# VectorE in place of ScalarE for the high fp16 parts of the third and fourth block

### Which function is being tuned?

```python
def attn(x, W_attn, W_k2, W_proj):          # x is already normalised; 2 x 2048 x 256, 16 heads of 16
    q, k = heads(x @ W_attn); v = heads(x)
    y = softmax(causal(q @ k.T * scale)) @ v
    e = v[1:] - y[:-1]
    k2 = heads(x[:-1] @ W_k2)
    qa = -leaky_relu(-q[1:] * scale, 0.02)
    ka = sigmoid(0.02 * k2 * scale)
    y2 = tril(qa @ ka.T) @ e
    return merge(y) @ W_proj + merge(shift(y2)) @ W_proj

x = x + layernorm(attn(layernorm(x)))
x = x + layernorm(ffn(layernorm(x)))        # ffn: (silu(x @ wg) * (x @ wu)) @ wd, int weights / 127
```

### What does the change do?

For blocks 2 and 3 (counted from 0), ScalarE skips steps X, S, K and V, and VectorE makes the high part itself, just ahead of the low part that it has made before too. Blocks 0 and 1 stay as they were.

```diff
 (ScalarE)
                         if name == "X":
                             n, k = args
+                            if n >= 2:
+                                continue
                             step_up(act, name, *args)
                             if n:
                                 nc.scalar.copy(xparts[:, k, 0], bank).then_inc(xt_hi, 1)
...
                             n, s = args if name == "S" else (NQ, 2 * args[0] + K)
+                            if n >= 2:
+                                continue
                             step_up(act, name, *args)
                             at_least(act, stored[s], 2 * 16 * n)
                             act.wait_ge(scale_ready, 3)
...
                         elif name == "V":
+                            continue
                             m, = args
                             act.wait_ge(qa_ready, m + 1)
                             act.wait_ge(stored[2 * m + Q], 2 * 16 * NQ)
 (VectorE, split)
                     else:
                         src, done, use = taken(name, *args)
 
+                    if n >= 2:
+                        dve.wait_ge(stored[s], 2 * 16 * n)
+                        if name == "V":
+                            dve.wait_ge(qa_ready, m + 1)
+                        nc.vector.tensor_scalar(hi_lo[:, s, 0], src, KA_UNIT if name == "K" else 1.0 if name == "S" else scale_of(Q), None, ALU.mult).then_inc(hi_ready, 1)
                     dve.wait_ge(hi_ready, i + 1)
 (VectorE, step X)
                             bank, done, use = taken("X", n, k)
+                            if n >= 2:
+                                nc.vector.tensor_copy(xparts[:, k, 0], bank).then_inc(xt_hi, 1)
                             dve.wait_ge(xt_hi, KT * (n - 1) + k + 1)
                             nc.vector.tensor_tensor(xparts[:, k, 1], bank, xparts[:, k, 0], ALU.subtract).then_inc(done, 1)
```

### Where does the old version spend its time?

The page is one execution under the profiler, slowest core; times in us unless marked ns, Lnnn a source line. Parts: engine busy times, 40 slices in busy tenths (PEclk is TensorE's granted clock), DMA queues, the critical chain, the costliest instruction groups (busy, mean ns, idle before and its releaser), DMA issues.

```text
span 398.0 us, 9017 instructions; the slowest of 8 cores (390.1 to 398.0 us)
## 1 busy us (share of the span) xinstructions
PE 361.3 (91%) x3515; PEld 151.1 (38%) x3515; DVE 149.0 (37%) x443; ACT 302.5 (76%) x374; POOL 87.6 (22%) x180
## 2 busy tenths in 40 slices
PE   6676999989999999999989889999999999998982
PEld 2333233323222323223222234454444455645462
DVE  3668354412423511424122012222223735252735
ACT  1145768998978999989999989899888998694031
POOL 7102445124123103021020304112101032301010
PEclk9898999999999999999999999999999999999988
DMA  7977674300443300126014263420200000000000
GB/s 157 105 176 206 205 182 105 122 2 2 122 116 68 107 15 2 67 54 171 16 66 137 44 127 88 134 48 8 41 9 2 9 3 7 2 28 2 2 0 30
DMA packets 35471, 27.74 MB, mean 70 GB/s; under 512 B 10961, under 2 KB 34642, under 8 KB 35410
## 3 DMA queue, kind: packets, MB, share of 16 engines
q1 hardware_dynamic: 35426, 27.12, 27.8%
HBM read 16.63 MB, written 10.49 MB: 68 GB/s over the span
## 4 chain that ended last, share of the span: by engine, by line
PE 71%; ACT 10%; issue 8%; DVE 7%; DMA 3%; DVEq 0%; POOL 0%; SPq 0%; ACTq 0%; POOLq 0%
PE o_ps L1065 28%; PE s_ps L1048 18%; ACT probs L568 8%; PE aux_ps L1111 4%; DMA w_all<-in_w_k 3%; PE aux_ps L1202 2%; PE aux_ps L1193 2%; PE aux_ps L1107 2%; PE aux_ps L1126 2%; PE aux_ps L1144 1%; PE aux_ps L1244 1%; PE s_ps L1144 1%; PE aux_ps L1134 1%; PE aux_ps L1137 1%; PE aux_ps L1222 1%
## 5 line engine op out<-in xcount | busy, mean ns | idle before, releaser
L568 ACT ACTIVATE probs<-s_ps 128x1024 f32<-128x1024 f32 (+3 forms) x312 | 274.0, 929 | 35.9 <-PE s_ps L1048 33.7
L1065 PE MATMUL o_ps<-probs,v_and_one 128*32 128x256 f32 (+3 forms) x1728 | 150.4, 445 | 0.4 <-POOL probs L512 0.4
L1048 PE MATMUL s_ps<-q_stack,k_stack 52*128 52x256 f16 (+3 forms) x864 | 113.4, 306 | 12.4 <-ACT probs L568 9.6
L1048 PEld LDWEIGHTS s_ps<-q_stack,k_stack 52*128 52x128 f16 x864 | 33.5, 93 | 130.9 <-ACT probs L568 88.6
L512 POOL TENSOR_SCALAR_AFFINE_SELECT probs<-probs 128x256 f32<-128x256 f32 x128 | 51.4, 412 | 139.9 <-ACT probs L568 138.5
L1065 PEld LDWEIGHTS o_ps<-probs,v_and_one 128*32 128x32 f32 x1728 | 40.3, 108 | 41.7 <-issue 28.1
L521 POOL TENSOR_TENSOR e_padded<-v_next,y_padded 128x256 f32<-128x256 f32 (+1 forms) x20 | 12.5, 625 | 120.6 <-DVE y_padded L800 120.6
L694 DVE SCALAR_TENSOR_TENSOR parts_sb<-aux_ps,parts_sb 128x512 f16<-128x512 f32 x14 | 9.7, 690 | 42.5 <-ACT parts_sb L596 42.5
L785 DVE COPY o_t<-o_ps 128x512 f32<-128x512 f32 (+1 forms) x20 | 11.6, 581 | 24.2 <-PE o_ps L1065 24.0
L1111 PE MATMUL aux_ps<-xn_t,w_parts 128*128 128x512 f16 x72 | 19.7, 382 | 0.0
L792 DVE TENSOR_SCALAR inv_sum<-aux_ps 128x16 f32<-128x16 f32 (+1 forms) x20 | 3.4, 170 | 40.4 <-PE aux_ps L1193 40.4
(11 more groups left out here) (162 smaller groups left out, 326.4 us busy)
## 6 DMA issues: line engine op xcount, KB each, us to landing
parts_dram<-parts_sb SPq DMA_DIRECT2D x20, 256.0 KB, 2.5
k_stack<-parts_dram SPq DMA_DIRECT2D x16, 192.0 KB, 3.6
q_stack<-parts_dram SPq DMA_DIRECT2D x16, 192.0 KB, 4.2
parts_dram<-parts_sb SPq DMA_DIRECT2D x20, 128.0 KB, 2.5
x_block<-in_x SPq DMA_DIRECT2D x4, 512.0 KB, 5.9
xn_dram<-xn_block SPq DMA_DIRECT2D x4, 512.0 KB, 4.2
v_next<-xn_dram SPq DMA_DIRECT2D x12, 128.0 KB, 2.4
ka_stack<-parts_dram SPq DMA_DIRECT2D x4, 192.0 KB, 3.6
```

Source lines behind the costliest of these rows:

```text
L568: nc.scalar.activation(pr[:, unit % PRING, half, :, t0:t1], s_ps[:, 2 * half:2 * half + 2, t0:t1], ACT.Exp, scale=exp_scale).then_inc(prob ...
L1048: last = nc.tensor.matmul(s_ps[:, 2 * half + odd, at + t0:at + LEN[q]], ks[of, pair, chunk * P:(chunk + 1) * P], qs[of, pair, OFF[q] + t0: ...
L1065: last = nc.tensor.matmul(o_ps[PAD * j:PAD * (j + 1), q % 2, t0:LEN[q]], va[:, chunk, v0:v0 + PAD], pr[:, unit % PRING, j // 2, j % 2, at ...
```

### How long did it take before?

| | |
|---|---|
| time, median of 3 runs | 396.17 us (394.8 to 397.66) |
| profiled execution, its own time | 399.71 us |
| span of its slowest core | 398.0 us (all cores 390.1 to 398.0) |
| granted TensorE clock of the cores, share of full speed | 0.983 to 0.993 |
| TensorE matmul busy | 361.3 us (91%) |
| ScalarE busy | 302.5 us (76%), of which exp 274.0 us |
| VectorE busy | 149.0 us (37%) |
| GpSimd busy | 87.6 us (22%) |

### Did it help?

The edit saved 0.52% of the run time.

The kernel after takes 393.76 us (median of 20 runs, 392.77 to 397.53); the kernel before, 396.18 us beside it (median of 20 runs, 394.49 to 397.66). The medians differ by 2.42 us. The ratio is estimated at 0.9948, 95% interval 0.9930 to 0.9965, which is 1.4 to 2.8 us less. The forecast was 393.8 us.

A forecast was written before the change was run, and what follows sets the result against it. TensorE was taken to bound the kernel while projections are threaded in, ScalarE from 200 to 220 us. Features and qa 2.12 us plus input copy 0.3 us made 2.4 us: 396.2 - 2.4 = 393.8 us, range 391.0 to 396.8.

The forecast's parts named there:

- Which engine limits where: TensorE limits from 160 to 180 us (busy 20.00 of 20 us), ScalarE from 200 to 220 us (busy 19.31 us).
- The term for features and qa: From 200 to 220 us: four chain copies, 2.71 us, give at most TensorE's free 2.12 us, counted in full.
- The term for the projections: Eight ScalarE copies: most fall where ScalarE waits for TensorE, so removing them gives nothing there.
- The input copies: One input copy of 0.60 us stands on the chain; half of it, 0.3 us, was counted as gain.
- VectorE has room: 16 added operations, about 11 us, fit: VectorE is busy 7.95 us from 160 to 180, 4.55 from 200 to 220.
- The low part ends at about the same time: On VectorE: the high part no longer queues behind an exp, balancing its slower operation; no size given.
- the way to the other side: VectorE's in-order row holds aux banks longer, delaying TensorE: 4.8 us net loss, 401.0 us; slower by over 1%: 0.07.

### Why was the prediction right in its time and wrong in three of its terms?

The main cause of the outcome: ScalarE's copies stood between exps where ScalarE was the limit, and VectorE, with room to spare, makes them without lengthening any group of heads. By the medians the time fell from 396.18 to 393.76 us (estimated ratio 0.9948, 95% interval 0.9930 to 0.9965). Measured from the last exp of one group of heads to the last exp of the next, 1.40 us come from the two feature and two qa copies, 0.59 us from eight projection copies, and 0.44 us went in the group that has the two input copies and the four projection copies of the fourth block; together 2.43 us. With the features and qa moved alone, the group that holds them went from 23.01 to 21.61 us, and no other moved.

**Which engine limits where: right on the whole.** The prediction read ScalarE as the limit where the features and qa are split, and TensorE where most projections are threaded in. Of the 2.43 us, 1.40 lie in the first of these. The group that holds the four projection copies of the fourth block kept its 26.60 us with only the projections moved.

**The term for features and qa: too large, 2.12 us against 1.40.** The four copies stand on the chain with 2.71 us, and the prediction capped this by the 2.12 us that TensorE has free in 20 us of the profile, and counted that in full. Two things were missed. First, an operation on a busy ScalarE costs less than it lasts, since the next one starts before it ends: the copy that started at 203.77 us lasted 0.60 us, and the next exp started at 204.25, 0.48 us later. From start to start the four copies took 0.48, 0.61, 0.48 and 0.61 us, 2.18 us in all, and not 2.71. The Trainium skill states (ScalarE: Activation LUTs, "What ACT_TABLE_LOAD costs") that back-to-back activations overlap by some 93 ns; the trace has 0.10 to 0.17 us at these four copies, a little more. Alone this would not have changed the term, since 2.18 us still lie above the cap. Second, and this made the term too large, ScalarE meets two new waits of 0.29 us for scores, behind TensorE's transposes. At each, two exps start 1.31 us apart instead of 0.92, which is 0.39 us lost; 2.18 - 2 x 0.39 is the 1.40 us. With the feature transposes on TensorE replaced by a shorter product (the transposed features left out), the first of these waits went, and the group fell by another 0.26 us. The cap of 2.12 us was never reached: TensorE still has 1.50 us free in the group, in three waits for ScalarE of 0.47 to 0.50 us. They lie in units without side work, where ScalarE's two exps are the limit with or without the copies.

**The term for the projections: nothing forecast, 0.59 us measured.** The prediction judged by the stretch from 160 to 180 us, in which TensorE is busy throughout. The last projection copy of the third block stands elsewhere, at 117.17 us in a row of exps with no wait between them; 0.36 us went there when only the projections moved, 0.11 and 0.12 us in two other groups. The chain had put 0.17 us on that copy, and "issue" pieces around it.

**The input copies: 0.3 us forecast, 0.44 us measured, and by another sum.** The prediction took half of the 0.60 us of the one copy that stands whole on the chain. Both input copies of the fourth block lie in that group of heads. Counted from the end of the group before, the exp behind the first starts 0.15 us sooner with all 16 copies moved, the exp behind the second 0.61 us sooner; then a new wait of 0.18 us for scores takes part of it back, and the group is 0.44 us shorter. With only the projections moved, that group stayed at 26.60 us, so the input copies are needed for its 0.44 us; the input copies alone were not tried. The two input copies of the third block gave nothing: the group that holds them took 14.93 us before and after.

The terms that were too small (by 0.59 and 0.14 us) balance the one that was too large (by 0.72 us). That the sum came out within 0.1 us of the measured time is luck, and the timed runs resolve the difference only to 1.4 to 2.8 us. The range, 391.0 to 396.8 us, held the time of the kernel before too, so that meeting it says little.

**VectorE has room: right.** The prediction added about 11 us to VectorE and called it free. Cutting the 16 new operations to one column each, which leaves the rest of the high parts unwritten, changed no group of heads, and the kernel took 393.78 us. **The low part ends at about the same time: right, and mostly sooner.** On core 4, in the 14 moved steps that read a bank (inputs, projections, features), the low part ended 1.45 to 1.46 us after TensorE's last write to the bank, and 2.90 us in the two with leaky ReLU between; before, it was 1.42 to 2.28 us, and 2.86 and 3.02 us in those two. **So the way to the other side, banks held longer by a row of VectorE operations, did not occur**: no group became longer, and the shortened operations gave nothing back.

### What carries over to other kernels?

An operation taken off an engine that runs without waits is worth the distance from its start to the start of the next one, less what the engine then waits longer for others; its duration and a neighbour engine's free time over a long window both overstated it here (2.71 and 2.12 us against 1.40). Look up each copy in the timeline of its engine, and not only the stretch that most of them share. A copy in a closed row of exps pays what no later wait takes back: the copy at 117.17 us took 0.47 us from start to start and gave 0.36, while three projection copies in the group before it gave 0.11 us together, since ScalarE came to wait for scores there. Where single spans scatter at the start, lengths between fixed points of the program (here the last exp of each group) still resolve a tenth of a microsecond.

### What did the runs show of the hardware?

VectorE's scaling of a 128x512 fp32 tile to fp16 took 692 ns from PSUM, and 483 ns from SBUF with a scale read from memory. ScalarE took 0.60 us from PSUM without such a scale; with one it took 0.69 us from PSUM and 0.71 to 0.75 us from SBUF. So SBUF is the faster source by 0.21 us for VectorE and not the faster one for ScalarE, and most of what ScalarE's SBUF copies took above 0.60 us came with the scale. That a PSUM source costs VectorE a mode is what the Trainium skill states (VectorE: DVE Perf Modes, "Why PSUM operands drop a tier").

One low part of qa, which reads two SBUF tiles, took 1.10 us instead of 0.753. It started at 207.26 us, while GpSimd's subtraction ran, and that subtraction took 0.90 us against a median of 0.73 (all eight cores show 1.09 to 1.10 and 0.89 to 0.90 us). In the timeline of the kernel after:

```profile
206.75 0.48 DVE L695 TENSOR_SCALAR parts_sb<-qa_t,part_scale 128x512 f16<-128x512 f32 x1
206.92 0.90 POOL L521 TENSOR_TENSOR e_padded<-v_next,y_padded 128x256 f32<-128x256 f32 x1 [7.92 <-DVE y_padded L810]
...
207.26 1.10 DVE L704 SCALAR_TENSOR_TENSOR parts_sb<-qa_t,part_scale,parts_sb 128x512 f16<-128x512 f32 x1
```

This fits the exclusive port pair of VectorE and GpSimd that the Trainium skill describes (SBUF — State Buffer, "SBUF: two separate sides"), where whoever comes second waits. VectorE's scaling, which started at 206.75 us, is what GpSimd came second to: with VectorE's new operations cut to one column, the subtraction took its usual 0.73 us, while the low part, still behind it, took 1.20 us. In both kernels the low part ended 0.54 to 0.55 us after the subtraction. The low part and the subtraction didn't meet in the kernel before, where the same low part took 0.753 us. It cost no time here: in the group of heads that holds both, no other engine waited for either.
